# Cross-attention of two layers: issue the score products of two units together in every second turn

## What was changed

In even turns TensorE now gets S of units k and k+1 one behind the other, ahead of PT and CO; in odd turns it gets no S. In the list SM of k-1 stands between the two, so the order of S and SM on VectorE is as it was within the turns. Jobs that were put between an even turn and the next odd one now stand behind S of the odd unit: U and DEN after turn 2, the residual add and norm after turn 4, LNT after turn 6, the residual add after turn 12.

```diff
     def cross_step(layer, k):
-        if k < UNITS:
-            put("S", layer, k)
-        if 0 <= k - 1 < UNITS:
-            put("SM", layer, k - 1)
-        if 0 <= k - 3 < UNITS:
-            put("PT", layer, k - 3)
-        if k < UNITS:
-            put("SE", layer, k)
-        if 0 <= k - 4 < UNITS:
-            put("CO", layer, k - 4)
+
+        def unit(what, n):
+            if 0 <= n < UNITS:
+                put(what, layer, n)
+
+        if k % 2 == 0:
+            unit("S", k)
+            unit("SM", k - 1)
+            unit("S", k + 1)
+        else:
+            unit("SM", k - 1)
+        unit("PT", k - 3)
+        unit("SE", k)
+        unit("CO", k - 4)
```

## The program it belongs to

```python
def _attn(xq, xkv, wq, wk, wv, wo, bo):      # layers 2 and 3
    q = (xq @ wq).reshape(b, sq, H, DH)      # H = 16, DH = 64
    k = (xkv @ wk).reshape(b, sk, H, DH)     # cross: sk = 77
    v = (xkv @ wv).reshape(b, sk, H, DH)
    score = jnp.einsum('bqhd,bkhd->bhqk', q, k) * DH ** (-0.5)
    w = jax.nn.softmax(score, axis=-1)
    o = jnp.einsum('bhqk,bkhd->bqhd', w, v).reshape(b, sq, INNER)
    return o @ wo + bo
...
x = _attn(_layernorm(x, ...), itself, ...) + x
x = _attn(_layernorm(x, ...), context, ...) + x
h = _layernorm(x, ...) @ ff_w1 + ff_b1       # then gate * gelu, ff_w2, + x
```

## The kernel as it stood

| what | value |
|---|---|
| measured, median of 3 | 1067.7 us (1064.2 to 1068.85) |
| profiled execution, its own time | 1070.0 us |
| its span | 1068.3 us |
| mean granted TensorE clock | 0.94 |
| busy: TensorE, VectorE, ScalarE, GpSimd | 925.0, 665.8, 464.8, 372.9 us |
| 630 to 636 us (steady turns): TensorE and VectorE busy | 6.00 and 5.83 of 6 us |
| 602 to 612 us (early turns of layer 2): TensorE and VectorE busy, clock | 8.36 and 5.72 of 10 us, 0.66 |

### Profiler output for the unedited kernel

One profiled execution on the slowest core, in us unless ns is written; L12 is line 12 of the kernel. 1 busy time (PEld: TensorE's weight loads), 2 busy tenths in 40 slices (PEclk: granted clock), 3 DMA queues, 4 the chain that ended last, 5 costly groups with the idle time before them and its releaser, 6 DMA issues.

```text
span 1068.3 us, 13856 instructions
## 1 busy us (share of the span) xinstructions
PE 925.0 (87%) x5276; PEld 559.6 (52%) x5276; DVE 665.8 (62%) x1204; ACT 464.8 (44%) x629; POOL 372.9 (35%) x264
## 2 busy tenths in 40 slices
PE   5999977778758999999999887689999999998877
PEld 2555643445434455554545686444555544457854
DVE  6777765664762766666555695446666665556953
ACT  5454553445423444444544343134444444443431
POOL 2242210000001565555344432005665544544420
PEclk9899998899877999999999898889999999998989
DMA  5000001003002000000000050000000000000000
GB/s 212 13 19 20 14 7 33 1 9 113 0 1 69 1 1 1 1 1 1 1 1 1 1 149 0 1 1 1 1 1 2 1 1 1 1 1 1 1 1 20
DMA packets 14301, 18.73 MB, mean 18 GB/s; under 512 B 1851, under 2 KB 11164, under 8 KB 14108
## 3 DMA queue, kind: packets, MB, share of 16 engines
q1 hardware_dynamic: 14236, 17.85, 5.5%
HBM read 14.58 MB, written 0.52 MB: 14 GB/s over the span
## 4 chain that ended last, share of the span: by engine, by line
PE 65%; DVE 23%; ACT 5%; issue 5%; POOL 1%; DVEq 0%; POOLq 0%; ACTq 0%
PE st L1013 11%; PE oacc L1029 11%; PE work L970 5%; PE work L987 4%; DVE mneg L1719 3%; PE work L977 3%; PE oacc L1050 3%; PE work L1291 3%; DVE mneg L1664 2%; PE oacc L1268 2%; PE work L1301 2%; PE oacc L1280 2%; DVE peak L1598 2%; PE work L1134 1%; PE work L1240 1%
## 5 line engine op out<-in xcount | busy, mean ns | idle before, releaser
L1719 DVE TENSOR_REDUCE mneg<-work 128x2 f32<-128x1024 f32 x128 | 156.0, 1222 | 99.2 <-PE work L987 98.9
L1395 ACT ACTIVATE probs<-st 128x1024 f32<-128x1024 f32 x128 | 131.1, 1024 | 104.2 <-PE st L1013 104.2
L894 POOL TENSOR_TENSOR psum<-psum,probs 128x1024 f32<-128x1024 f32 x64 | 151.2, 2363 | 67.5 <-ACT probs L1395 64.2
L894 POOL TENSOR_TENSOR psum<-probs 128x1024 f32<-128x1024 f32 x32 | 76.1, 2379 | 202.1 <-ACT probs L1395 202.1
L1029 PE MATMUL oacc<-probs,v 128*64 128x512 f32 x512 | 139.4, 623 | 0.0
L905 POOL TENSOR_TENSOR x_res<-x_res,rows 128x512 f32<-128x512 f32 x20 | 25.8, 1290 | 190.5 <-DVE z L1560 184.2
L1715 DVE TENSOR_TENSOR lo<-work,hi 128x1024 fp32r<-128x1024 f32 x32 | 39.2, 1224 | 72.6 <-ACT hi L1464 72.4
L1664 DVE TENSOR_REDUCE mneg<-work 128x8 f32<-128x616 f32 (+4 forms) x55 | 51.0, 942 | 35.6 <-PE work L1204 21.7
L987 PE MATMUL work<-hi 64*128 64x512 f32 x256 | 64.8, 502 | 6.4 <-DVE lo L1715 4.7
L970 PE MATMUL work<-hT,wa 128*128 128x512 f32 x128 | 64.2, 624 | 1.2 <-DVE rden L1589 0.9
L1453 ACT ACTIVATE probs<-work 77x1024 f32<-77x1024 f32 (+3 forms) x50 | 46.1, 928 | 42.6 <-PE work L1240 42.5
(11 more groups left out here) (226 smaller groups left out, 1917.0 us busy)
## 6 DMA issues: line engine op xcount, KB each, us to landing
kp<-k SPq DMA_DIRECT2D x32, 64.0 KB, 2.0
wa<-wts_in SPq DMA_DIRECT2D x2, 832.0 KB, 6.3
wb<-wts_in SPq DMA_DIRECT2D x1, 1344.0 KB, 11.6
rows<-rows_in SPq DMA_DIRECT2D x1, 896.0 KB, 6.6
w_l3m<-wts_in SPq DMA_DIRECT2D x1, 768.0 KB, 4.3
w_l2m<-wts_in SPq DMA_DIRECT2D x1, 768.0 KB, 4.1
ks<-k SPq DMA_DIRECT2D x32, 19.5 KB, 1.8
x_res<-x_in SPq DMA_DIRECT2D x2, 256.0 KB, 4.1
```

The costliest lines, as they stand in the source:

```text
L894: pool.tensor_tensor(total, one, probs2[:, u], ALU.add).then_inc(pair_added, 1)
L1395: act.activation(probs2[:, u], st[:, :, :], ACT.Exp, scale=HB ** -0.5).then_inc(st2_taken, 1)
L1719: dve.tensor_reduce(mneg[:, u, 0:HB + 1:HB], w[:, :, :], AX.X, ALU.max, negate=True).then_inc(work_free[it.slot], 1)
```

## Measured

The edit hardly moved the run time (-0.29%).

The kernel after the change took 1062.78 us (median of 19 runs) and the kernel before 1065.3 us beside it (19 runs): ratio 0.9971, with a 95% interval of 0.9959 to 0.9984, so about 3.1 us less (1065.3 x 0.0029); the two medians alone differ by 2.5 us. The profiled execution took 1061.54 us.

What follows compares the result with a forecast made beforehand. TensorE was taken to set the pace narrowly in the steady turns, 2.52 us per unit against VectorE's 2.43. From 1067.7 us, 0.6 for pairs and 0.5 for openings were subtracted, giving 1066.6 us, range 1063.0 to 1070.5.

Steps and rivals of the forecast that it cites:

- First term: Steady turns, both layers: each pair's second unit saves 0.09 us on its first score product on TensorE, 0.6 us in all.
- Second term: Turn openings: unit 3's wait goes, most of VectorE's wait moves to unit 4; 0 to 1 us per layer, 0.5 counted.
- Third term: Transpose of the norm after turn 6: it shifts, and a wait of about a us there only changes place.
- The fear of more low clock: Second S of a pair waits for its buffer, TensorE clocks low more often: 2 to 3 us lost per layer, 1073 us.

## Review

### Why the prediction was close and still wrong

**The direction was right, the size was not.** Forecast were 1.1 us less, 1066.6 us, in a range of 1063.0 to 1070.5; measured were 3.1 us less, ratio 0.9971, and 1062.78 us, 0.2 us below the range. The 0.2 us come from the baseline: the forecast was subtracted from 1067.7 us, a median of three, and 19 runs of the same kernel gave 1065.3. Taken from there, the range would have begun at 1060.6. What stays wrong is the size of the gain, 3.1 us against 1.1. The forecast that the change stays within 0.5% held.

**The main cause** is idle time of VectorE that went in turns 2 to 8 of each cross-attention, because the scores of unit 3 now come ahead of the folded values and the denominators, and the norm and its transpose come one unit later. In the first traces VectorE's waits there fell from 1.53 + 2.57 + 1.19 us to 1.47 + 1.50 + 0.26, and the maxima of unit 8, counted from the first score product, from 35.04 to 32.69 us in layer 2 and from 35.21 to 32.67 in layer 3; a second trace of each kernel gave 35.04 to 33.64 and 35.24 to 33.63. That is 1.4 to 2.5 us in each layer, 3.0 to 4.9 in both, read against traces of the kernel before that took longer than it usually does. With these turns alone reordered the kernel ran at a ratio of 0.9965 (0.9948 to 0.9983); with only the later turns paired at 0.9996 (0.9977 to 1.0015).

**First term: 0.6 us from pairs in the steady turns; it was 0.** The prediction said that the second unit's first score product would not pay the 0.09 us that it costs to follow value products. It does not, but the transposes that now follow value products do: 1.12 us from value products to transposes against 1.04 to scores. Two units take 5.02 us after and took 2 x 2.52 before. From unit 8 to unit 12 it is 10.06 us before and 10.04 after. The step that failed is that it counted a change-over saved at one place as time saved for the pair; each pair still has two runs of value products, and something must follow each. With only units 8 to 15 paired the sums of unit 15 came 0.09 and 0.04 us sooner.

**Second term: 0 to 1 us per layer from the openings, counted as 0.5 us for both layers; it was 0.9 to 1.3 in each.** In part it came as described: the wait for unit 3 (1.53 us) went, and TensorE idled 3.58 us until unit 2 was read. The step that failed is that most of the wait moves to unit 4. A wait of 1.47 us for the denominators came in its place, and the wait for unit 4 did not grow but fell, from 2.57 to 1.50 us.

From the start of TensorE behind its idle time to the maxima of unit 4 it was 8.43 us before (602.59 to 611.02) and 7.18 after (600.45 to 607.63), in these parts:

| part | before | after |
|---|---|---|
| denominators and scores of unit 3 (with 1.05 us idle); after: first folded values and denominators | 3.05 | 3.64 |
| transposes | 1.06 | 0.67 |
| second folded values | 3.19 | 1.73 |
| scores of unit 4, up to its maxima | 1.13 | 1.14 |

The low clock lay on nearly all of this but the last part before, and after on the first folded values, which took 3.38 us instead of 1.95 (granted clock 0.56 and 1.00). The second folded values ran at 1.00 in place of 0.51. So the gain of the opening came through the clock as well as through the order: the transposes and the second folded values took 1.85 us less (4.25 less 2.40), the part ahead of them 0.59 more. Of the clock this term said nothing. In all nine traces of this study the low clock lies on the second folded values of layer 2 where the scores of unit 3 stood behind the first ones, and on the first where unit 3 came ahead of them. Of the 12.4 us of waits for scores that the term was read from, 4.0 were for unit 0 at the start of the two layers and never at stake; 3.1 were for unit 3 and 5.3 for unit 4.

**Third term: the wait at the norm's transpose "changes place"; it became smaller.** VectorE had waited 1.19 us for the norm, since its transpose came when VectorE had only the sums of unit 5 to do. Behind unit 7 it has the maxima and shift of one more unit, and the wait is 0. In its place stands a wait for the scores of unit 8, of 0.26 us in one execution of the whole change and 0.94 in another, so that between unit 4 and unit 8 the kernel won 1.2 us a layer in the first execution and 0.4 to 0.5 in the second, where 0 was forecast. The two differ by the clock: in the second execution the low clock came after TensorE's idle time ahead of the norm's transpose, and the scores of unit 8 took 1.76 us up to its maxima where they had taken 1.15.

**The fear of more low clock did not come true.** The kernel was not slower; over the 24 us from the first score product on the granted clock was 0.86 before and 0.93 after.

**Neighbouring score products are not what helped.** With only the units of the later turns paired the ratio was 0.9996. With the scores of units 5 and 7 put back behind the transposes and value products, and the norm and its transpose left where the change has them, the kernel ran at 0.9960 (0.9943 to 0.9976), the whole change in the same comparison at 0.9972 (0.9954 to 0.9990). Units 2 and 3 stayed neighbours there; between their scores the kernel before has no transposes or value products of another unit, only the folded values and the denominators, so for them to be neighbours and to come ahead of those is one and the same change.

**What stays open.** The traces show more than the clock on the wall: from the first score product of layer 2 to the end the kernel took 474.94 us before and 468.66 after, 6.3 us less, and second traces gave 474.88 and 469.02, where 3.1 us were measured. Both traces of before are of executions well above its median (1070.0 and 1068.91 us against 1065.3 and 1064.82), so a usual execution of it loses less at some place, inside the turns or outside, and no trace shows which. Nor do the parts add up in time: with only units 2 and 3 paired the ratio was 0.9965, with only units 4 to 7 paired 0.9963, each about the whole, though inside the turns the first won 0.85 and 0.22 us in the two layers and the second 0.84 and 0.83. Those are 1.07 and 1.67 us, and even the near ends of the two intervals (0.9983 and 0.9981) mean 1.8 and 2.0 us. Their traces had won 6.8 and 5.3 us more between the turns of layer 2 and those of layer 3, where no instruction was changed and the granted clock over one stretch of 76 us was 0.91 in place of 0.82. One block of 32 products there took 5.44 us before and 3.81 in these two; after the whole change it took 5.44 in both traces, so that gain is not in its 3.1 us.

The single executions, each with its mean granted clock, allow a rough split. Gathered from all comparisons that list it, the kernel before and the whole change have medians of 1067.1 us (16 executions) and 1062.7 (7) at a mean clock of 0.947, 1065.1 (8) and 1064.1 (9) at 0.949, and 1063.6 (9) and 1061.4 (4) at 0.953: 4.4, 1.0 and 2.2 us less at equal clock. So a gain is there at equal mean clock. Besides, the low mean clocks became rarer: 20 of 70 executions of the kernel before have a mean clock of 0.945 or lower, and 1 of 31 of the whole change. How much of the 3.1 us comes from where the order leaves the low clock was not measured by itself.

### What to carry to other kernels

When independent work is put between the turns of a pipeline, look at what its consumer waits for on the engine that sets the pace, and move the producer one unit earlier or the consumer one unit later; part of a wait of about a unit's length goes that way (here 5.29 us became 3.23), and putting like instructions side by side may bring nothing. Count a saved change-over over the whole period, for what follows in its place has one too. Where single executions of one program differ by more than the effect (here 1061.9 to 1070.05 us for the kernel before in one comparison), take marks inside the trace, from two traces of the same kernel, before reading a cause from a span, and look how far the profiled execution lies from the median.

### What the runs showed of the hardware

The same program met the low clock at different places: ten value products took 1.28 us in one trace and 2.34 in the other, at a granted clock of 1.00 and 0.50, where TensorE had stood idle for 3.51 and 3.52 us shortly ahead of them. A block of 32 products that no edit touched took 5.44 us, at a mean granted clock of 0.69, in the trace before and 3.81, at 1.00, in the traces of two orders that ended the turns of layer 2 0.84 and 0.85 us sooner; with one trace of each order it is not shown that the order did it. And a run of score products behind value products costs 0.09 us more on its first, while transposes behind value products start 0.08 us later than scores do.
